# Filling a scratch tensor with pad rows: from 30 copies in the sync engine's tile loop to 8 copies on ScalarE's queue ahead of it

## The chip, the cores and the metric

The kernel runs on one core of a Trainium2 chip. The metric is device time in microseconds (us), the median of the runs of one kernel. A profiled execution gives the rows that are shown; its times are counted from the start of its span.

## The reference

A block of a perceiver-like network on `x` of 128 sequences with 32 rows of 512, all in float32:

```python
x = x + cross_attention(layernorm(x), ctx)      # ctx: 128 x 257 x 256, 16 heads of 32
x = x + self_attention(layernorm(x))            # 32 rows per sequence, 16 heads
x = x + experts(layernorm(x))                   # router, best 2 of 4 experts for every row
```

Each expert is itself an attention over the rows of a sequence that chose it, with its own weights. The rows of other experts don't take part:

```python
logits = x @ router_w + router_b
probs = softmax(logits); top2 = top_k(probs, 2)
for e in range(4):
    member = (top2 == e).any(-1)
    q, k, v = (xg @ wq[e] + bq[e]), (xg @ wk[e] + bk[e]), (xg @ wv[e] + bv[e])
    att = softmax(where(valid, q @ k.T * 0.5, -1e9))
    out += weight * ((att @ v) @ wo[e] + bo[e])
```

## The kernel before

The program has four phases, one behind the other with a barrier between them. `norm_phase` normalises `x` and makes the queries of the cross attention. `cross_phase` is the cross attention over 32 tiles of 128 rows (4 sequences each). `self_phase` is the self attention with the router, and scatters each row twice, once for each of its experts, into a scratch tensor in device memory, `rows_scratch` (`comp_d`). `moe_phase` reads that tensor in blocks of 256 rows and runs the experts.

A row of `comp_d` has `ROW` = 544 numbers, 2,176 B: 512 of data and 32 of codes. Places that no scattered row reaches must hold a pad row (zeros, two ones, a marker and an index that points nowhere), so the whole tensor is filled with pad rows before the scatter. That filling is done in `cross_phase`, from an SBUF tile `pad` of 128 partitions with one pad row each, which GpSimd writes with four memsets at the phase's start (`fill_pads`, semaphore `s_pad`). The tensor needs `REGIONS` = 17,984 rows.

`cross_phase` gives each engine a program of its own, and semaphores join them. Every engine has a function `slot(i, j)` for sequence `j` of tile `i`, and `tiles` runs it for four sequences of the first tile, a loop over tiles 1 to 30, and the last tile. The order within an engine's program is the order in the code; nothing is reordered.

- TensorE, per slot: turns the probabilities (L672), makes keys and values of the next pair of sequences in chunks (L640), the next sequence's scores into `bank_s` (L659), the sums over the values (L691), and, once per tile, the projection.
- The vector engine takes the maxima of the scores (L879) and moves values out of PSUM (L873).
- ScalarE converts the context, moves keys out (L788), takes the exponentials of the scores, which empties `bank_s` (L801), and moves half of the turned probabilities (L809). Ahead of its slots it converts the weights, the last of them `wo` (L775, called in L834), and takes the exponentials of the very first sequence (L835).
- GpSimd makes the low halves of the context and the share of the 257th context row (`tail_of`).
- The sync engine issues every load and store of the phase on its one queue: context `ct` (L495), the 257th rows' values `vl` (L499, four small DMAs for a pair of sequences), queries `qt` (L543), `xt` (L537), the store of the result (L528). The scores of a tile's first sequence wait for `qt`, which has one buffer and is loaded when the scores of the tile before have been made.

The filling copies are in the sync engine's `slot`. At `j == 1` of tiles 1 to 30, behind the load of `xt`, `fill(i - 1)` issues one DMA (L523) of `FILL` = 600 rows from 120 partitions, each partition's row five times. The four loads of `vl` come next on the same queue. The sync engine waits for all 30 copies at the phase's end (L562).

Of the kernel before, what the change touches and what calls it, by code (L numbers as in the profile page):

```python
# [15 lines left out]
F32 = mybir.dt.float32  # L16
# [8 lines left out]
P = 128  # L25
# [13 lines left out]
TILES = TOK // P  # L39
# [14 lines left out]
ROW = D + META  # L54
# [5 lines left out]
ROWS = BLOCKS * NB  # L60
COMP = ROWS + 2 * HALO
REGIONS = EXPERTS * TOK + (EXPERTS - 1) * N + 2 * HALO
FILL_P = 120
FILL = FILL_P * -(-REGIONS // (FILL_P * (TILES - 2)))
QB = P // 2
CODES = 26
WCOL = D + CODES
# [29 lines left out]
def wait(eng, seen, *waits):  # L97


    for s, value in waits:  # L100
        eng.wait_ge(s, value)
        eng.sem_inc(seen, 1)


def bc_mid(ap, n):

    return ap.unsqueeze(1).broadcast_to([ap.shape[0], n, ap.shape[1]])
# [261 lines left out]
def due(eng, s, value):  # L369

    if not isinstance(value, int) or value > 0:
        eng.wait_ge(s, value)
# [12 lines left out]
def cross_phase(nc, x_d, q_d, ctx_d, ctx_t_d, wk_d, wv_d, wo_d, bias_d, bo_d, vl_d, x1_d, comp_d):  # L385
# [4 lines left out]
    with ExitStack() as ctx:  # L390
# [35 lines left out]
        pad = sb("c_pad", [P, ROW])  # L426
# [46 lines left out]
        s_pad = sem("c_s_pad")  # L473
        s_pad_out = sem("c_s_pad_out")
# [5 lines left out]
        def tiles(eng, slot):  # L480
            for j in range(B):
                slot(0, j, first=True)
            with eng.Fori(1, TILES - 1) as i:
                for j in range(B):
                    slot(i, j)
            for j in range(B):
                slot(TILES - 1, j, last=True)
# [3 lines left out]
        @block.sync  # L491
        def _(sp):
            def load_ct(p, b):
                for s in range(PAIR):
                    sp.dma_start(ct[b][:, :, s, :], ctx_t_d[p * PAIR + s][:, :, 0:LM]).then_inc(s_ct_in[b], 16)  # L495

            def load_vl(p, b):
                for g in range(C):
                    sp.dma_start(vl[b][g * LQ:(g + 1) * LQ],  # L499
                                 vl_d[bass.ds(p * PAIR, PAIR), g * P:(g + 1) * P].unsqueeze(0)  # L500
                                 .broadcast_to([LQ, PAIR, P])).then_inc(s_vl_in[b], 16)

            sp.dma_start(end[:], ctx_d[:, LM, :]).then_inc(s_end_in, 16)
            sp.dma_start(w32[:], wk_d).then_inc(s_wk_in, 16)
            sp.dma_start(bias[:], bias_d).then_inc(s_wk_in, 16)
            load_ct(0, 0)
            sp.dma_start(v32[:], wv_d).then_inc(s_wv_in, 16)
            sp.dma_start(qt[:], q_d[:, :, 0:P]).then_inc(s_q_in, 16)
            load_ct(1, 1)
            sp.dma_start(wo32[:], wo_d).then_inc(s_wo_in, 16)  # L510
            sp.dma_start(bo[:], bo_d.broadcast_to([P, D])).then_inc(s_wo_in, 16)
            sp.wait_ge(s_k_free[0], KV0[0])
            sp.dma_start(vl_d, v_end[:]).then_inc(s_v_end_out, 16)
            sp.wait_ge(s_v_end_out, 16)
            load_vl(0, 0)
            load_vl(1, 1)
            for b in range(2):
                sp.wait_ge(s_ct_lo, b + 1)
                load_ct(2 + b, b)
            sp.wait_ge(s_pad, 4)  # L520

            def fill(n):
                sp.dma_start(comp_d[bass.ds(n * FILL, FILL)].rearrange("(k p) c -> p k c", p=FILL_P),  # L523
                             bc_mid(pad[0:FILL_P], FILL // FILL_P)).then_inc(s_pad_out, 16)

            def store(i):
                wait(sp, s_seen, (s_x1, i + 1))
                sp.dma_start(x1_d[i], x1[:]).then_inc(s_out, 16)  # L528

            def slot(i, j, first=False, last=False, near_last=False):  # L530
                m = i * B + j
                p = 2 * i + j // 2
                if j == 1:
                    if not first:
                        store(i - 1)
                        wait(sp, s_seen, (s_xb, i))
                    sp.dma_start(xt[:], x_d[i]).then_inc(s_x_in, 16)  # L537
                    if not first and not last:
                        fill(i - 1)
                if j == 2 and not last:  # L540

                    wait(sp, s_seen, (s_s, HG * (m + 2)))
                    sp.dma_start(qt[:], q_d[:, :, bass.ds(i * P + P, P)]).then_inc(s_q_in, 16)  # L543
                if j % 2 == 1 and not last:
                    wait(sp, s_seen, (s_tail, m + 1))
                    load_vl(p + 2, j // 2)
                    if not near_last:
                        wait(sp, s_seen, (s_ct_lo, p + 3))
                        load_ct(p + 4, j // 2)

            for j in range(B):
                slot(0, j, first=True)
            with sp.Fori(1, TILES - 2) as i:
                for j in range(B):
                    slot(i, j)
            for j in range(B):
                slot(TILES - 2, j, near_last=True)
            for j in range(B):
                slot(TILES - 1, j, last=True)
            store(TILES - 1)  # L560
            sp.wait_ge(s_out, 16 * TILES)
            sp.wait_ge(s_pad_out, 16 * (TILES - 2))  # L562

        @block.gpsimd
        def _(pool):
# [207 lines left out]
        def _(act):  # L773
            def w_hi(src, dst):
                nc.scalar.activation(dst[:], src[:], ACT.Copy).then_inc(s_w_hi, 1)  # L775
# [15 lines left out]
            def exps(i, j, rows, first=False):  # L791

                m = i * B + j
                b = j % 2
                if rows[0] == 0 and not (first and j < 2):
                    act.wait_ge(s_t, 2 * m - 2)
                    act.wait_ge(s_tail, m - 1)
                    act.wait_ge(s_inv, m - 1)
                for r in rows:
                    act.wait_ge(s_max, HG * m + r + 1)  # L800
                    nc.scalar.activation(probs[b][:, r, :], bank_s[r][:, 0:LK], ACT.Exp, bias=negmax[b][:, r:r + 1],  # L801
                                         accum_out=total[b][:, r:r + 1]).then_inc(s_exp, 1)
# [8 lines left out]
            def output_hi(i):  # L811
                act.wait_ge(s_ot, (i + 1) * B)
                due(act, s_proj, i)
                nc.scalar.activation(oth[0][:], ot[:], ACT.Copy).then_inc(s_o_hi, 1)
# [17 lines left out]
                keys(0, g, 0)  # L832
            act.wait_ge(s_wo_in, 32)
            w_hi(wo32, wo[0])  # L834
            exps(0, 0, range(HG), first=True)  # L835

            def slot(i, j, first=False, last=False):
# [21 lines left out]

            tiles(act, slot)  # L860
            output_hi(TILES - 1)

        @block.vector
        def _(dve):
# [1933 lines left out]
def program(nc, x, ctx, ctx_t, w, w_k, w_v, bias_p, bias_o, r_w, r_b, out):  # L2798
    x_t = x.rearrange("(t p) d -> t p d", p=P)
    out_t = out.rearrange("(t p) d -> t p d", p=P)  # L2800
    q_d = nc.dram_tensor("q_scratch", (P, C, TOK), F32).ap()
    vl_d = nc.dram_tensor("vl_scratch", (BATCH, D), F32).ap()
    x1_d = nc.dram_tensor("x1_scratch", (TILES, P, D), F32).ap()
    comp_d = nc.dram_tensor("rows_scratch", (FILL * (TILES - 2), ROW), F32).ap()
    values_d = nc.dram_tensor("values_scratch", (COMP, D), F32).ap()
    table_d = nc.dram_tensor("table_scratch", (BLOCKS, 8), F32).ap()
    expert_d = nc.dram_tensor("where_scratch", (2, BLOCKS), I32).ap()
    norm_phase(nc, "n0", x_t, None, q=(w[0], bias_p[0, :, 0], q_d))
    cross_phase(nc, x_t, q_d, ctx, ctx_t, w_k, w_v, w[1], bias_p[0], bias_o[0:1], vl_d, x1_d, comp_d)
    self_phase(nc, SELF_SCALE, w[2:6], bias_p[1], bias_o[1:2], x1_d, out_t, r_w, r_b.broadcast_to([P, EXPERTS]),  # L2810
               comp_d, table_d, expert_d)
    moe_phase(nc, EXPERT_SCALE, w[6:6 + 4 * EXPERTS].rearrange("(l m) p c n -> l m p c n", m=4),
              bias_p[2:2 + EXPERTS], bias_o[2:2 + EXPERTS].unsqueeze(1), comp_d, table_d, expert_d, values_d, out)
# [46 lines left out]
```

## Time and profile before

| | before |
|---|---|
| median of 3 runs | 3242.43 us (3241.72 to 3245.17) |
| the profiled execution | 3245.17 us, span 3243.5 us |
| TensorE busy | 3084.0 us, 95% of the span |
| vector engine, ScalarE, GpSimd busy | 1921.8, 1606.1, 1595.7 us |
| moved by DMA | 448.69 MB, 138 GB/s on average |

In the rows, PE is TensorE's matmuls and PEld its weight loads, DVE the vector engine, ACT ScalarE, POOL GpSimd; SPq and ACTq are the sync engine's and ScalarE's instruction streams where they issue DMAs. The duration of a DMA issue is the time that the issuing engine spent on that instruction, not that of the transfer. `L523` is line 523 of the kernel; a tile's buffer numbers are left out, and a prefix names the phase (`c_` is the cross phase). The phase's 32 tiles take most of the stretch from 131 to 1310 us.

### The profile page before, as it was taken

How to read it: one execution, taken by the hardware profiler on the slowest of the kernel's cores; microseconds unless marked ns; L12 is line 12 of the kernel's file. 1: busy time of each engine (PE TensorE's matmuls, PEld its weight loads, DVE VectorE, ACT ScalarE, POOL GpSimd, SP SyncE). 2: the span in 40 equal slices, each digit the busy share in tenths (PEclk: the TensorE clock that was granted, in tenths of full speed). 3: DMA queues.
4: the chain of work that ended last, by engine and by line, in shares of the span. 5: the costliest groups of instructions: out<-in, count | busy, mean ns of one | idle time of the engine just before them, and what ended most of it. 6: DMA issues, size and time to landing. Idle time of an engine off the chain costs nothing. (4 is left out here: it accounts for less than half of the span.)

```text
span 3243.5 us, 102985 instructions
## 1 busy us (share of the span) xinstructions
PE 3084.0 (95%) x40987; PEld 2515.7 (78%) x40987; DVE 1921.8 (59%) x3873; ACT 1606.1 (50%) x3283; POOL 1595.7 (49%) x1233
## 2 busy tenths in 40 slices
PE   7899999999999999599999959999999999999997
PEld 6677777777777777377877758888888888888885
DVE  5254454445445545266665647677676767777675
ACT  3354445444544454222222226666666666666663
POOL 1022222222222222345556436787777777777774
PEclk9899999999999999799999979999999999999998
DMA  4323332333333322211222147666666666666661
GB/s 168 122 63 91 107 92 87 92 108 92 86 93 108 91 85 78 85 60 68 81 92 86 55 152 247 218 208 215 206 220 216 211 214 206 230 214 213 208 210 54
DMA packets 279919, 448.69 MB, mean 138 GB/s; under 512 B 95301, under 2 KB 160966, under 8 KB 260952
## 3 DMA queue, kind: packets, MB, share of 16 engines
q1 hardware_dynamic: 258520, 380.76, 37.3%
q0 software_dynamic: 16320, 51.40, 4.2%
q10 hardware_dynamic: 4800, 12.58, 1.0%
q8 instruction: 203, 3.33, 0.4%
q14 instruction: 76, 0.62, 0.1%
HBM read 328.52 MB, written 119.25 MB: 138 GB/s over the span
## 5 line engine op out<-in xcount | busy, mean ns | idle before, releaser
L2169 POOL TENSOR_TENSOR e_w<-e_raw,e_w 128x1024 fp32r<-128x1024 f32 x272 | 649.7, 2406 | 179.8 <-ACT e_w L2457 177.9
L2256 PE MATMUL e_bank_k<-e_xt,e_w 128*128 128x256 f32 x3360 | 466.2, 289 | 2.1 <-DVE e_xt L2673 1.7
L2256 PEld LDWEIGHTS e_bank_k<-e_xt,e_w 128*128 128x128 f32 x3360 | 420.1, 190 | 17.2 <-issue 6.2
L640 PE MATMUL c_bank_k<-c_cth,c_wk 128*128 128x512 f32 x1536 | 415.1, 412 | 0.8 <-DVE c_vend L925 0.8
L640 PE MATMUL c_bank_k<-c_wv,c_cth 128*128 128x512 f32 x1536 | 413.9, 411 | 0.0
L801 ACT ACTIVATE c_probs<-c_bank_s,c_negmax 128x257 f32<-128x257 f32 x512 | 236.8, 473 | 244.9 <-DVE c_negmax L879 244.9
L873 DVE COPY c_v<-c_bank_k 128x512 f32<-128x512 f32 x256 | 177.1, 692 | 292.5 <-PE c_bank_k L640 290.7
L640 PEld LDWEIGHTS c_bank_k<-c_cth,c_wk 128*128 128x128 f32 x1536 | 271.1, 190 | 82.4 <-issue 26.4
L640 PEld LDWEIGHTS c_bank_k<-c_wv,c_cth 128*128 128x128 f32 x1536 | 269.9, 189 | 80.2 <-issue 26.0
L2514 ACT ACTIVATE e_ex<-e_ex 128x512 f32<-128x512 f32 x280 | 176.4, 631 | 257.9 <-DVE e_ex L2682 257.7
L2457 ACT ACTIVATE e_w<-e_raw 128x1024 fp32r<-128x1024 f32 x272 | 279.5, 1057 | 3.5 <-DMA e_raw<-w 2.6
L590 POOL TENSOR_TENSOR c_tail<-c_vl,c_probs 128x128 f32<-128x128 f32 x128 | 52.9, 413 | 460.2 <-ACT c_probs L801 460.2
L2680 DVE TENSOR_REDUCE e_negmax<-e_bank_s 128x4 f32<-128x512 f32 x280 | 191.4, 683 | 136.0 <-PE e_bank_s L2326 136.0
L573 POOL TENSOR_TENSOR c_cth<-c_ct,c_cth 128x1024 fp32r<-128x1024 f32 x64 | 152.9, 2390 | 240.1 <-ACT c_cth L783 240.1
L788 ACT ACTIVATE c_kt<-c_bank_k,c_bias 128x512 f32<-128x512 f32 x256 | 176.4, 689 | 137.3 <-PE c_bank_k L640 136.4
L2274 PE MATMUL e_bank_k<-e_w,e_oth 128*128 128x512 f32 x840 | 227.9, 415 | 7.6 <-POOL e_oth L2195 5.3
L2274 PE MATMUL e_bank_k<-e_w,e_xt 128*128 128x512 f32 x840 | 229.5, 409 | 0.3 <-POOL e_w L2169 0.2
L2682 DVE TENSOR_TENSOR e_ex<-e_bank_s,e_negmax 128x512 f32<-128x512 f32 x280 | 193.6, 692 | 9.6
L1316 PE MATMUL a_bank_p<-a_xn,a_w 128*128 128x512 f32 x768 | 194.0, 405 | 1.4 <-DVE a_xn L1652 1.4
L2337 PE MATMUL e_bank_t<-e_ident,e_ex 128*128 128x128 f32 x1120 | 170.5, 275 | 17.2 <-ACT e_pt L2520 14.6
L2274 PEld LDWEIGHTS e_bank_k<-e_w,e_oth 128*128 128x128 f32 x840 | 154.3, 194 | 39.6 <-issue 8.0
L879 DVE TENSOR_REDUCE c_negmax<-c_bank_s 128x1 f32<-128x257 f32 x512 | 181.4, 417 | 3.9 <-PE c_bank_s L659 0.5
(254 smaller groups left out, 5729.5 us busy)
## 6 DMA issues: line engine op xcount, KB each, us to landing
e_raw<-w SPq DMA_DIRECT2D x140, 1024.0 KB, 6.0
rows_scratch<-c_pad SPq DMA_DIRECT2D x30, 1275.0 KB
e_vw<-values_scratch SPq DMA_DIRECT2D x140, 256.0 KB, 2.9
c_ct<-ctx_t SPq DMA_DIRECT2D x128, 256.0 KB, 3.1
e_xr<-rows_scratch SPq DMA_DIRECT2D x35, 512.0 KB, 8.5
values_scratch<-e_vs SPq DMA_DIRECT2D x70, 256.0 KB, 2.0
e_bo<-bias_o SPq DMA_DIRECT2D x35, 256.0 KB, 5.8
n_x<-x SPq DMA_DIRECT2D x8, 1024.0 KB, 5.4
```

The source lines that it names most:

```text
L640: last = nc.tensor.matmul(bank_k[k][:], lhs, rhs, start=(c == 0 and q == 0), stop=(c == CC - 1 and q == 2))
L788: nc.scalar.activation(kt[b][:, g, :, 0:LM], bank_k[k][:].rearrange("p (s k) -> p s k", s=PAIR), ACT.Identity, bias=bias[:, 1, g:g + 1]).t ...
L801: nc.scalar.activation(probs[b][:, r, :], bank_s[r][:, 0:LK], ACT.Exp, bias=negmax[b][:, r:r + 1], accum_out=total[b][:, r:r + 1]).then_in ...
L873: nc.vector.tensor_copy(v[b][:, s, u, :], bank_k[k][:]).then_inc(s_k_free[k], 1)
L879: nc.vector.tensor_reduce(negmax[j % 2][:, r:r + 1], bank_s[r][:, 0:LK], X, ALU.max, negate=True).then_inc(s_max, 1)
L1316: last = nc.tensor.matmul(bank_p[k][:], lhs, rhs, start=(c == 0 and n == 0), stop=(c == C - 1 and n == 2))
L2169: nc.gpsimd.tensor_tensor(w[m][1][part], raw[m][part], w[m][0][part].bitcast(F32), ALU.subtract).then_inc(s_w_split, 1)
L2256: last = nc.tensor.matmul(bank_k[bank][:, part * NB:(part + 1) * NB], w[m][a][:, c, g * P:(g + 1) * P], xt[d][:, c, :], start=(c == 0 and ...
L2274: last = nc.tensor.matmul(bank_k[bank][:], lhs[a][:, c, cols], w[m][d][:, c, :], start=(c == 0 and q == 0), stop=(c == C - 1 and q == 2))
L2457: nc.scalar.activation(w[m][0][part], raw[m][part], ACT.Copy).then_inc(s_w_hi, 1)
L2680: nc.vector.tensor_reduce(negmax[:, r, :], bank, X, ALU.max, negate=True).then_inc(s_max, 1)
L2682: nc.vector.tensor_tensor(ex[:, r], bank, bc_last(negmax[:, r, :], P), ALU.add).then_inc(s_shift, 1)
```

## The change

The 30 copies leave the sync engine's loop. ScalarE issues eight copies in their place, behind the conversion of `wo` and ahead of the first exponentials: four quarters of the tensor, each cut into 4,480 rows (128 partitions, each partition's row 35 times) and the 16 rows that are left. ScalarE waits for `s_pad` ahead of them and for their completion at its program's end. The tensor has 17,984 rows instead of 18,000.

```diff
-FILL_P = 120
-FILL = FILL_P * -(-REGIONS // (FILL_P * (TILES - 2)))
...
         @block.sync
...
-            sp.wait_ge(s_pad, 4)
-
-            def fill(n):
-                sp.dma_start(comp_d[bass.ds(n * FILL, FILL)].rearrange("(k p) c -> p k c", p=FILL_P),
-                             bc_mid(pad[0:FILL_P], FILL // FILL_P)).then_inc(s_pad_out, 16)
...
                     sp.dma_start(xt[:], x_d[i]).then_inc(s_x_in, 16)
-                    if not first and not last:
-                        fill(i - 1)
...
-            sp.wait_ge(s_pad_out, 16 * (TILES - 2))
...
             w_hi(wo32, wo[0])
+            act.wait_ge(s_pad, 4)
+            for k in range(4):
+                lo = k * (REGIONS // 4)
+                for a, b in ((lo, lo + 4480), (lo + 4480, lo + REGIONS // 4)):
+                    rows = min(P, b - a)
+                    act.dma_start(comp_d[a:b].rearrange("(k p) c -> p k c", p=rows),
+                                  bc_mid(pad[0:rows], (b - a) // rows)).then_inc(s_pad_out, 16)
             exps(0, 0, range(HG), first=True)
...
             tiles(act, slot)
             output_hi(TILES - 1)
+            act.wait_ge(s_pad_out, 8 * 16)
...
-    comp_d = nc.dram_tensor("rows_scratch", (FILL * (TILES - 2), ROW), F32).ap()
+    comp_d = nc.dram_tensor("rows_scratch", (REGIONS, ROW), F32).ap()
```

## Rows read from the trace of the kernel before

**Rows 1.** The page: busy tenths and granted clock in 40 slices; the copy's issues.

```profile
PE   7899999999999999599999959999999999999997
...
PEclk9899999999999999799999979999999999999998
...
rows_scratch<-c_pad SPq DMA_DIRECT2D x30, 1275.0 KB
```

**Rows 2.** Windows: busy us of each engine, granted clock, DMA share, GB/s.

```profile
286.63:1258.04 971.41, 971.41 (x14256) 730.08 (x14255) 483.76 (x1215) 480.70 (x1268) 248.82 (x270) 1.00 0.33 94
```

**Rows 3.** Waits of weight loads, 286.6 to 1258 us: total, times, longest.

```profile
PEld c_bank_k L640 <- issue: 44.6, 108, 0.4
PEld c_bank_o L691 <- issue: 39.2, 108, 0.4
PEld c_bank_s L659 <- issue: 18.1, 108, 0.2
```

**Rows 4.** Line 523, the copy: issue ns min/median/max, first and last start.

```profile
L523 SPq DMA_DIRECT2D rows_scratch<-c_pad x30: 378/378/458, 215.4 to 1258.0; - x30
```

**Rows 5.** Timeline of the sync queue: start, us, line, issue, how many.

```profile
173.07 1.26 SPq L499 DMA_DIRECT2D c_vl<-vl_scratch  x3
...
215.39 0.42 SPq L523 DMA_DIRECT2D rows_scratch<-c_pad  x1
216.19 6.15 SPq L499 DMA_DIRECT2D c_vl<-vl_scratch  x4
...
1258.61 4.62 SPq L499 DMA_DIRECT2D c_vl<-vl_scratch  x3
```

**Rows 6.** Line 499, the loads of `vl`: at 172 to 176, at 215 to 223.

```profile
L499 SPq DMA_DIRECT2D c_vl<-vl_scratch x4: 317/427/428, 173.1 to 174.4; - x4
...
L499 SPq DMA_DIRECT2D c_vl<-vl_scratch x4: 347/1485/2285, 216.2 to 221.2; - x4
```

**Rows 7.** Windows while the first copy drains (columns as rows 2).

```profile
217.00:218.00 1.00, 1.00 (x6) 0.86 (x5) 0.81 (x2) 0.00 (x0) 0.00 (x1) 1.00 1.01 379
218.00:219.00 1.00, 1.00 (x8) 0.83 (x7) 0.39 (x2) 0.00 (x0) 1.00 (x1) 1.00 0.91 222
219.00:220.00 1.00, 1.00 (x6) 0.82 (x6) 0.47 (x2) 0.60 (x1) 0.27 (x1) 1.00 0.90 213
...
216.50:222.50 6.00, 6.00 (x60) 4.49 (x59) 3.15 (x8) 1.62 (x3) 1.62 (x3) 1.00 0.89 259
```

**Rows 8.** Timeline of ScalarE at the place of the change.

```profile
156.15 1.90 ACT L775 ACTIVATE c_wo<-c_wo 128x2048 fp32r<-128x2048 f32 x1
162.36 0.48 ACT L801 ACTIVATE c_probs<-c_bank_s,c_negmax 128x257 f32<-128x257 f32 x1 [4.31 <-DVE c_negmax L879]
```

**Rows 9.** Timeline of TensorE there.

```profile
161.04 0.72 PE L659 MATMUL c_bank_s<-c_kt,c_qt 32*32 32x257 f32 x32
164.35 0.66 PE L672 MATMUL c_bank_t<-c_ident,c_probs 128*128 128x128 f32 x4 [2.59 <-ACT c_probs L801]
```

**Rows 10.** Line 344, ScalarE's stores of 1 MB in the norm phase: issue ns.

```profile
L344 ACTq DMA_DIRECT2D q_scratch<-n_qt x8: 548/554/685, 37.2 to 126.0; - x8
```

**Rows 11.** Window while the first of those stores drains (columns as rows 2).

```profile
39.50:40.50 1.00, 1.00 (x6) 0.78 (x5) 1.00 (x3) 0.59 (x2) 0.00 (x0) 1.00 1.02 377
```

**Rows 12.** Window at the start of the expert phase's matmuls (columns as rows 2).

```profile
1923.65:1926.80 3.15, 3.15 (x14) 3.15 (x15) 3.15 (x3) 1.82 (x2) 0.00 (x0) 0.50 1.08 268
```

**Rows 13.** Timeline of the sync queue: the first and the third load of `qt` in the loop order.

```profile
185.89 0.54 SPq L543 DMA_DIRECT2D c_qt<-q_scratch  x1
...
259.62 0.54 SPq L543 DMA_DIRECT2D c_qt<-q_scratch  x1
```

**Rows 14.** Timeline of TensorE: the scores that wait for that third load.

```profile
265.21 0.72 PE L659 MATMUL c_bank_s<-c_kt,c_qt 32*32 32x257 f32 x32
```

**Rows 15.** Timeline of the sync queue: first and last of eleven loads at the phase's start.

```profile
131.41 0.35 SPq L503 DMA_DIRECT2D c_end<-ctx  x1
...
137.39 0.44 SPq L511 DMA_DIRECT2D c_bo<-bias_o  x1
```

## The prediction

> **What bounds the kernel now.** I read the page first. TensorE is busy for 95% of the span, and the granted clock is at full level in nearly every slice; the dips are at the joins of the phases, and the cross phase (from slice 3 on) has none after its start [rows 1]. Then I took the steady part of the cross phase by itself, from the third filling copy to the last (27 passes of the tile loop): TensorE's matmuls cover 971.41 of 971.41 us at clock 1.00, while the 16 DMA engines are at a third and ScalarE at half [rows 2]. So nothing that the sync queue does there is on the path that sets the end. The only gaps in that stretch are short ones on the weight-load side, put down to "issue" [rows 3]; the reader should keep them for the second rival.
>
> Next I read the copy itself: 30 issues of 0.38 us, 1275 KB each [rows 1, 4]. What follows it on its own queue matters more than the copy. Four small loads of `c_vl` are issued behind it. Where no copy went before, they are issued at 0.33 to 0.43 us each (three of them in 1.26 us); behind the copy the same four take 6.15 us, one of them 2.29 us alone [rows 5, 6]. The copy's own issue returned at once, but the queue then held its later issues until 222.34 us, which is when the copy's bytes were out: the DMA engines are at a share of 0.9 to 1.0 in the three microseconds from 217 [rows 7]. The last copy of the 30 shows the same hold (4.62 us for three loads) [rows 5]. A queue therefore takes a copy of this size without a wait but not what comes a few places behind it; that engine stands in its instruction stream until the copy has drained. On the sync engine this costs nothing, because [rows 2] leave no wait of TensorE.
>
> Last I read the place where the change puts the copies. ScalarE finishes the conversion of `c_wo` at 158.05 us and starts the first exponentials at 162.36 us, waiting 4.31 us for the maxima; TensorE then waits 2.59 us for those exponentials (its first turn, 164.35 us) [rows 8, 9]. This is the start of the pipeline: TensorE has done all that it can do without them.
>
> **The change, part by part.**
>
> *Removed: 30 issues of the copy, and the holds behind them.* 30 x (0.38 + 6.15 - 4 x 0.43) = 144 us of the sync engine's time [rows 4 to 6]. Price on the path: nothing, as TensorE covers all of [rows 2]. If that cover were not there it would be a gain of up to those 144 us; a gain of that kind is excluded by 971.41 of 971.41. The bytes stay the same: 17,984 rows of 2,176 B are 39.13 MB, against 30 x 1275 KB = 39.17 MB.
>
> *Moved: `s_pad` is waited for on ScalarE.* The pads are written with four memsets early in the phase; the copy on the sync queue waited for the same count. ScalarE comes to it at 158 us: nothing. The final wait for the eight copies stands behind the last `output_hi`, some 1,000 us after they drained, instead of on the sync engine: nothing.
>
> *Added: eight issues on ScalarE, in front of the first exponentials.* In order they are large, small, four times over: 4,480 rows (9.75 MB, 7.5 of the old copies) and 16 rows. The issue instructions alone: ScalarE's own 1 MB stores take 0.55 us each [rows 10], so 8 x 0.55 = 4.4 us against 4.31 us of idle time [rows 8]. If that were all, the price would be about 0.1 us.
>
> It is not all, by [rows 5 to 7]. A hold came behind 600 rows; the first large copy brings 4,480, and three more as large are behind it. So ScalarE should stand until most of the 39.13 MB have left. Behind it wait all exponentials of the first sequence, then TensorE's first turn, sums and the second sequence's scores (`bank_s` is read out by those exponentials), then the vector engine and GpSimd's `tail_of`, then the sync queue's next loads. TensorE idles for the whole hold. What it could do beforehand (eight chunks, one set of scores) is done already by 161.8 us [rows 9].
>
> How long is the hold? Two factors.
>
> (a) *The rate.* While the old copy drained, 216.5 to 222.5 us, the core moved 259 GB/s, at best 379, at the slow stretches 213 to 222 [rows 7]. ScalarE's own store of 1 MB in rows of 2,048 B ran at 377 [rows 11]. So the drain of 39.13 MB is 104 us at 377, 151 at 259, 184 at 213. I take 259: it is the same tensor, the same source tile and the same rows of 2,176 B, and the old copy held the high rate for one microsecond before it fell. The share was 0.90 and 0.91 in the slow stretches. The Trainium skill ("DMA: Bandwidth & Descriptors", section "Why a DMA increments its semaphore by 16 and not by 1") has a rule for how many of the 16 engines a copy is spread over, the largest number up to 16 that divides the slowest dimension; by it the old copy with 120 partitions used 15 and the new ones with 128 use 16. The sum by that rule would be a drain of 151 x 15/16 = 142 us, 8 us off the hold; no row here tells 15 busy engines from 16 that wait at times.
>
> (b) *The share that must have drained before ScalarE is let go.* At the least, the last large copy stands at the queue's head when its two issues are taken: 75%. At the most, like the fourth small load in [rows 5], nearly everything: 96%. I take 90%, nearer the upper end, since that load got in only at the copy's end.
>
> The first bytes of the old copy moved some 1.6 us after its issue (215.39; the rate rises to 379 at 217) [rows 5, 7]. So ScalarE is free at 158.05 + 1.6 + 0.9 x 151 = 295.6 us, and the exponentials start there instead of at 162.36: +133.2 us. TensorE then starts from a long rest. At the expert phase's start the clock was 0.50 for 3.15 us of busy TensorE, and near 1.00 in the page's slices behind that [rows 1, 12], which is 1.6 us lost; I put 2.
>
> *The tail of the drain.* The last tenth (15 us) runs beside the restarted pipeline. The tightest load there is `c_qt`: issued at 259.62, its scores start at 265.21, so 5.6 us of room [rows 13, 14]. The first such load comes 23.5 us after the first exponentials (162.36 and 185.89) [rows 8, 13], behind the tail: nothing. If ScalarE is let go earlier, the tail is longer and a load or two may come late, at most 1 or 2 us each.
>
> **Sum.** +133 + 2 = +135 us. The profiled execution took 3245.17 us (span 3243.5 and 1.7 around it), so 3380 on that execution; it lies 2.7 above the median of the three, and I forecast against the median: 3242.4 + 135 = **3378**. With the ends: 0.75 x 104 gives 3242.4 + 75.3 + 2 = 3320; 0.96 x 184 gives 3242.4 + 174 + 2 = 3418.
>
> **The rivals.**
>
> *ScalarE isn't held: no change.* For it: eleven loads went out from 131.41 to 137.83 us on the sync queue at about 0.6 us each, the last in 0.44, so a queue takes many DMAs when each puts few rows on it [rows 15]. The price is then the 0.1 us above, and the drain beside the first four or five tiles, where `c_qt` has 5.6 us of room: 3242 to 3255. Against it: four loads behind 600 rows were held, at the first copy and at the last [rows 5]. This is also what one sentence of the Trainium skill would give ("DMA: Bandwidth & Descriptors", section "Issuing engines are not separate DMA queues"): that issuing a DMA costs the sequencer's time alone, usually little beside the DMA itself. By that rule the time is about 3243. The trace agrees for the copy's own issue (0.38 us), and not for those behind it. Chance 0.11.
>
> *Faster: the copies do cost TensorE time in the loop.* The place is the weight loads' idle time "issue" in [rows 3]: 101.9 us over 27 tiles. The matmul's ends are modelled, so some of it might be real, and the copy stands in one slot of four; at most a quarter, 25 us, can be the copy's. If ScalarE isn't held as well, the time is 3217 to 3236. It decides if the gaps in the slot of the copy are longer than in the others. Against it: they come 108 times, four to a tile, none over 0.4 us. Chance 0.03.
>
> *Half a hold.* If the queue lets ScalarE go when two of the four large copies are out: 0.5 x 104 to 151 us, so 3294 to 3317. Nothing in the profile shows such room behind a large copy. Chance 0.08.
>
> *A slower drain.* 39 MB in one stretch settle at less than the 213 GB/s of the old copy's slow stretches, since the old ones had 30 us of rest between them: over 3418. Chance 0.06.
>
> **How the numbers follow.** The forecast (3320 to 3418) has 0.72. The range 3290 to 3430 takes in the half hold and the nearer part of the slow drain, and leaves out the two rivals at or under no change (0.14) and the far slow end, about 2 in 10. A measurement of this kernel tells about 0.2% (6.5 us) from no change. Faster: 0.03. Same: 0.09, most of the first rival. Slower: 0.88, the rest.
>
> **What would show it.** ScalarE's queue holds an issue of the copy for tens of microseconds, three times over, from 158 us on. TensorE has a gap of over 100 us before the first turn, put down to ScalarE's exponentials. The page's slices show 230 GB/s or more there. The tile loop keeps its 36.0 us ((1258.0 - 215.4) / 29 between the copies of before, [rows 4]), and the four `c_vl` issues are short in every tile. It is wrong if the eight issues take half a microsecond each (first rival), or if the loop gets shorter (second).

## The result and the profile after

| | before | changed |
|---|---|---|
| median | 3243.8 us (4 runs, 3241.72 to 3246.93) | 3336.84 us (4 runs, 3328.74 to 3342.98) |
| ratio, 95% interval | | 1.0285 [1.026, 1.0309] |
| the profiled execution | 3245.17 us, span 3243.5 us | 3341.65 us, span 3339.9 us |

The change costs 93 us. The page of the changed kernel shows at once where. The slices that answer to [rows 1] are the second to fourth: TensorE is at rest in the third (its digit is 0), where the core moves 400 GB/s.

```profile
PE   7709999999999999779999968999999999999997
...
PEclk9859999999999999889999979999999999999998
...
GB/s 164 152 400 80 64 55 57 62 58 57 58 61 57 58 62 57 68 53 52 111 74 72 77 96 254 201 203 216 218 199 210 221 214 204 211 220 216 213 205 64
...
rows_scratch<-c_pad ACTq DMA_DIRECT2D x4, 9520.0 KB, 32.8
```

ScalarE's timeline at the place of the change (start, us, line; the eight issues are L830) and TensorE's answer to [rows 8, 9]:

```profile
155.61 20.89 ACTq L830 DMA_DIRECT2D rows_scratch<-c_pad  x2
156.19 1.90 ACT L765 ACTIVATE c_wo<-c_wo 128x2048 fp32r<-128x2048 f32 x1
176.53 73.29 ACTq L830 DMA_DIRECT2D rows_scratch<-c_pad  x6
249.86 0.48 ACT L791 ACTIVATE c_probs<-c_bank_s,c_negmax 128x257 f32<-128x257 f32 x1 [91.78 <-issue]
```

```profile
161.09 0.72 PE L649 MATMUL c_bank_s<-c_kt,c_qt 32*32 32x257 f32 x32
251.85 1.12 PE L662 MATMUL c_bank_t<-c_ident,c_probs 128*128 128x128 f32 x4 [90.05 <-ACT c_probs L791]
```

The issues of line 830 one by one, each from a window of its own (the first large one, and then the four small ones), and the time from issue to landing:

```profile
L830 ACTq DMA_DIRECT2D rows_scratch<-c_pad x1: 450/450/450, 155.6 to 155.6; - x1
L830 ACTq DMA_DIRECT2D rows_scratch<-c_pad x1: 20398/20398/20398, 156.1 to 156.1; - x1
L830 ACTq DMA_DIRECT2D rows_scratch<-c_pad x1: 22987/22987/22987, 177.7 to 177.7; - x1
L830 ACTq DMA_DIRECT2D rows_scratch<-c_pad x1: 23530/23530/23530, 201.4 to 201.4; - x1
L830 ACTq DMA_DIRECT2D rows_scratch<-c_pad x1: 24175/24175/24175, 225.6 to 225.6; - x1
...
DMA to landing us min/median/max: 29.1/32.8/33.7
```

The reader should see that a large copy is taken at once (0.45 us for 9.75 MB) and that each 16-row copy behind one stands 20 to 24 us. Those four make 91.1 us. The large copies landed at 184.7, 209.1, 233.6 and 258.0 us, and the small ones behind them were let go at 176.5, 200.7, 224.9 and 249.8: each time some 8 us before the copy ahead had landed.

The exponentials start at 249.86 us in place of 162.36: 87.5 us late. What follows is shifted by as much and no more: the vector engine's additions that finish a tile's result run from 300.8 to 1404.6 us where they ran from 212.3 to 1316.5, so 88.5 us late at the first and 88.1 at the last of 32 (the kernel before, then the changed one).

```profile
L917 DVE TENSOR_TENSOR c_x<-c_bank_o,c_xb x32: 691/692/694, 212.3 to 1316.5; 128x512 f32<-128x512 f32 x32
...
L915 DVE TENSOR_TENSOR c_x<-c_bank_o,c_xb x32: 690/691/692, 300.8 to 1404.6; 128x512 f32<-128x512 f32 x32
```

The rest of this profile's 96 us comes in the expert phase, which took 1313 us before (1923.7 to 3236.7) and 1322 us here (the last matmuls before, then the first and the last here):

```profile
L2274 PE MATMUL e_bank_k<-e_w,e_oth x840: 387/395/776, 1981.4 to 3236.7; 128*128 128x512 f32 x168
...
L2254 PE MATMUL e_bank_k<-e_xt,e_w x3360: 274/281/582, 2011.6 to 3280.1; 128*128 128x256 f32 x198
...
L2272 PE MATMUL e_bank_k<-e_w,e_oth x840: 388/398/775, 2069.4 to 3333.4; 128*128 128x512 f32 x168
```

While ScalarE stands, the DMA engines are full. TensorE is at rest from 161.81 us, and its granted clock falls to the lower of its two levels, 1.2 GHz: 0.53 on average over the hold, and 0.50 still when TensorE starts again (columns as [rows 2]):

```profile
160.00:249.00 89.00, 1.80 (x37) 0.81 (x36) 4.79 (x7) 0.00 (x0) 0.00 (x0) 0.53 1.05 401
252.00:257.60 5.60, 5.60 (x47) 3.77 (x48) 0.70 (x2) 1.28 (x2) 0.55 (x2) 0.50 1.03 388
257.60:270.00 12.40, 12.40 (x208) 9.37 (x209) 6.55 (x18) 7.37 (x21) 3.99 (x5) 1.00 0.14 33
```

### The profile page after: what moved, and what is told of

It reads as the page before. It is cut to its first block and busy times, and to the rows that moved or that the text cites. A ratio compares the mean times of both kernels' runs of the same rounds, so it can differ in the third digit from the quotient of the medians.

```text
span 3339.9 us, 102905 instructions
## 1 busy us (share of the span) xinstructions
PE 3090.4 (93%) x40987; PEld 2519.2 (75%) x40987; DVE 1919.1 (57%) x3873; ACT 1606.4 (48%) x3283; POOL 1596.2 (48%) x1233
## 3 DMA queue, kind: packets, MB, share of 16 engines
q8 instruction: 203, 3.33, 0.4%
## 5 line engine op out<-in xcount | busy, mean ns | idle before, releaser
L662 PE MATMUL c_bank_t<-c_ident,c_probs 128*128 128x128 f32 x1024 | 154.4, 273 | 91.6 <-ACT c_probs L791 90.2
L662 PEld LDWEIGHTS c_bank_t<-c_ident,c_probs 128*128 128x128 f32 x1024 | 127.6, 141 | 127.0 <-ACT c_probs L791 90.9
```

The source lines that it names most:

```text
L662: last = nc.tensor.transpose(bank_t[:, r * P:(r + 1) * P], probs[j % 2][:, r, u * P:(u + 1) * P], ident[:])
```

## The experiments

Three theories stood against each other. A: a queue takes a copy of any size at once and holds what is issued behind it until the copy is nearly out. B: an engine is held by the bytes that it has put on its queue itself. C: the loss is the load on the DMA engines, which makes other loads late. Ratios below are to runs of the kernel before on the same chip (its median there was 3249.76 us for the first four and 3248.41 us for the last three).

**One copy, with nothing behind it.**

```diff
-            for k in range(4):
-                lo = k * (REGIONS // 4)
-                for a, b in ((lo, lo + 4480), (lo + 4480, lo + REGIONS // 4)):
+            for a, b in ((0, 64), (64, REGIONS)):
```

> The same filling from ScalarE's queue at the same place, cut otherwise: a copy of 64 rows first, then one of 17,920 rows (1,120 rows on each of 16 DMA engines). Theory A (a queue takes a copy of any size at once, and holds the issue behind it until some 64 rows per engine are left): nothing large stands ahead of an issue of ScalarE, so both issues take about half a microsecond, the first exponentials start at 162 to 164 us, and the time is 3240 to 3252 us, ratio 1.000 to 1.003. Theory B (an engine is held by the bytes that it has put on its queue itself, so the large copy holds its own issue): ScalarE stands some 90 us, 3320 to 3340 us. Theory C (the loss is the load on the DMA engines, 400 GB/s for 100 us, which makes the loads late): ScalarE isn't held, but TensorE waits for loads, 3290 us or more.

Measured: 3257.29 us, ratio 1.003 [1.0019, 1.0041]; the ratio is at the upper end of theory A's range, the time 5 us above it. Line 828 holds both issues (ns min/median/max), and ScalarE's timeline has the first exponentials at 161.01 us, waiting for the maxima as before:

```profile
L828 ACTq DMA_DIRECT2D rows_scratch<-c_pad x2: 523/970/1416, 154.2 to 154.8; - x2
```

```profile
161.01 0.48 ACT L791 ACTIVATE c_probs<-c_bank_s,c_negmax 128x257 f32<-128x257 f32 x1 [4.31 <-DVE c_negmax L875]
```

An issue of 17,920 rows takes 1.42 us at most. That rules out B, and C as the main cause: the same bytes move and some 84 of the 93 us are gone. The 0.3% that is left is a loss clear of no change, and the waits of TensorE from 164 to 300 us name most of it (the last tile's result is 9.4 us late in this profile, 1325.9 for 1316.5):

```profile
PE c_bank_s L649 <- DMA c_qt<-q_scratch: 8.0, 3, 3.1
```

Three tiles run beside the drain (379 GB/s from 160 to 278 us), and in each the scores of the next tile's first sequence wait 2 to 3 us for `qt`, the load with 5.6 us of room in [rows 13, 14]. So C has a part, 8 us, when there is work beside the drain.

The same run shows that the hold belongs to the queue and not to something that both issuing engines share. While ScalarE's large copy drains, the sync engine's queue goes on issuing: its slowest four loads of `vl` there take 4.82 us, against 1.73 at that place before.

```profile
171.72 4.82 SPq L497 DMA_DIRECT2D c_vl<-vl_scratch  x4
```

**The same two copies in the other order.**

```diff
-            for a, b in ((0, 64), (64, REGIONS)):
+            for a, b in ((64, REGIONS), (0, 64)):
```

> The two copies of the run before in the other order: 17,920 rows, then 64. Theory A: the issue of the 64 rows stands until 64 of 1,120 rows per engine are left, some 92 us as in the changed kernel, first exponentials at 250 us, 3325 to 3345 us. Theory B: the same. Theory C: as the run before, since the same bytes move at the same time.

Measured: 3337.62 us, ratio 1.0272 [1.0257, 1.0286], as the changed kernel. Line 828:

```profile
L828 ACTq DMA_DIRECT2D rows_scratch<-c_pad x2: 436/47156/93875, 155.1 to 155.6; - x2
...
DMA to landing us min/median/max: 102.1/102.6/103.2
...
rows_scratch<-c_pad ACTq DMA_DIRECT2D x1, 38080.0 KB, 102.1
```

The 17,920 rows were taken in 0.44 us and the 64 rows behind them stood 93.9 us. Against the run before, only the order of two issues differs, and 80 us hang on it. This is the plainest proof of A. It also gives the drain by itself: from issue to landing 102.1 us for the 38.99 MB of the large copy, of which the first 1.6 are latency by the prediction's working, so 388 GB/s.

**Four large copies with nothing between or behind.**

```diff
+            for a, b in ((0, 64), (64, 4544), (4544, 9024), (9024, 13504), (13504, REGIONS)):
```

> 64 rows first, then the four copies of 4,480 rows with nothing between or behind them. Theory A: each waits for the one ahead to be down to 64 rows per engine, the last one holds nothing; ScalarE is free when the third is nearly out, 157.7 + 0.0872 x (840 - 64) = 225 us, so the first exponentials come 63 us late and the time is 3304 to 3318 us. Theory B: four times the bytes count as before, 3325 us or more. Theory C: as the changed kernel, 3330 to 3340 us.

Measured: 3317.4 us, ratio 1.0203 [1.0188, 1.0218], 66 to 68 us. The last three issues take 66.71 us together and ScalarE is free at 224.75 us; 225 was worked out for that, from the pace of a row and 64 rows left on each DMA engine. So it is the copy ahead that holds, and the last one holds nobody.

```profile
157.99 66.71 ACTq L828 DMA_DIRECT2D rows_scratch<-c_pad  x3
224.75 0.48 ACT L791 ACTIVATE c_probs<-c_bank_s,c_negmax 128x257 f32<-128x257 f32 x1 [65.58 <-issue]
```

**The one copy on the sync engine's queue.**

```diff
                     sp.dma_start(xt[:], x_d[i]).then_inc(s_x_in, 16)
+                    if first:
+                        sp.wait_ge(s_pad, 4)
+                        fill()        # 64 rows, then 17,920 rows
```

> 64 rows and then 17,920 rows, issued on the sync engine's queue behind the first load of xt in place of ScalarE's. Theory A: ScalarE is free and the first tile runs on time; the sync engine's next loads (vl at 173 us, then qt at 186 us, which TensorE needs at 193 us) stand until some 250 us, so TensorE waits in the second tile instead of the first: 60 to 70 us late, 3300 to 3315 us. Theory C (bandwidth alone): as the first run. That the hold belongs to ScalarE's queue and not to the sync engine's would give no more than 10 us.

Measured: 3325.24 us, ratio 1.023 [1.0215, 1.0245], 75 us; 10 us above the forecast's upper end. The kind of loss is the forecast one. The four loads of `vl` behind the copy stand 79.88 us, `qt` is behind them, and TensorE waits for it:

```profile
157.14 2.42 SPq L522 DMA_DIRECT2D rows_scratch<-c_pad  x2
173.37 79.88 SPq L497 DMA_DIRECT2D c_vl<-vl_scratch  x4
253.37 1.26 SPq L493 DMA_DIRECT2D c_ct<-ctx_t  x2
254.74 1.30 SPq L543 DMA_DIRECT2D c_qt<-q_scratch  x1
```

```profile
264.50 1.17 PE L659 MATMUL c_bank_s<-c_kt,c_qt 32*32 32x257 f32 x32 [71.00 <-DMA c_qt<-q_scratch]
```

What the forecast missed is the way of `qt` once it is issued: 9.8 us to the scores (254.74 to 264.50). That its data comes behind the rest of the copy and the loads ahead of it on the same queue is argued only; it fits that the large copy landed at 261.0 us, after `qt` was issued. The same 39 MB cost 75 us on this queue and 8 to 10 on ScalarE's, where nothing is issued behind them. The Trainium skill says that DMAs of all issuing engines run on the same 16 DMA engines and interleave, and that issuing from several engines saves the sequencer's time only ("DMA: Bandwidth & Descriptors", section "Issuing engines are not separate DMA queues"). The trace agrees on the shared engines (8.0 us of TensorE's waits in the first experiment) and not on "only": a queue that holds a large copy keeps its own engine's later loads from being issued at all.

**The changed kernel, cut into 120 partitions.**

```diff
-                for a, b in ((lo, lo + 4480), (lo + 4480, lo + REGIONS // 4)):
-                    rows = min(P, b - a)
+                for a, b in ((lo, lo + 4440), (lo + 4440, lo + REGIONS // 4)):
+                    rows = min(120, b - a)
```

> The changed kernel with its four large copies cut to 120 partitions x 37 rows (4,440 rows, then 56), as the copies of before were cut. It asks why the old copies moved at 259 GB/s and the new ones at 400. Theory A (the cut into 120 partitions is the slow thing): 250 to 270 GB/s, a hold of some 140 us, 3375 to 3390 us. Theory B (120 partitions only leave one of 16 DMA engines out): 375 GB/s, the hold some 6 us longer than in the changed kernel, 3338 to 3348 us. Theory C (the old copies were slow because of what moved beside them in the loop): 400 GB/s and 3330 to 3343 us.

Measured: 3430.33 us, ratio 1.0567 [1.0549, 1.0584], 182 to 184 us and slower than each theory gave. The drain runs at 208 GB/s:

```profile
160.00:340.00 180.00, 2.29 (x40) 1.21 (x38) 5.00 (x7) 0.00 (x0) 0.00 (x0) 0.52 0.87 208
```

TensorE rests here too, and the copies are the same but for the cut. So the cut halves the rate, and C's reading of the old copies' 259 GB/s (other traffic) falls. One engine of 16 left out would give 375 GB/s; 120 partitions cost far more than that sixteenth. The busy share of 0.87 with half the bytes says that most of the loss is not idle engines but slower rows. In the trace's records a row takes 85 to 95 ns in the changed kernel; here a fifth of the rows do, and three quarters take 150 to 170. What slows them was not tried: the cut changes at once the partitions that are read, how the rows fall to the DMA engines, and the distance in device memory between a partition's rows (120 or 128 rows of 2,176 B).

**The kernel before, with 128 partitions in its copies.**

```diff
-FILL_P = 120
+FILL_P = 128
```

> The kernel before with 128 partitions in each of its 30 copies (640 rows in place of 600; the tensor has 19,200 rows). Theory A: the copy drains at 380 to 400 GB/s in some 3.5 us and the four loads of vl behind it take 1.7 to 4 us in place of 6.15. Theory C: as before, about 259 GB/s and 6 us. Either way TensorE covers it: the same time as before within 0.2%.

Measured: 3245.71 us, ratio 0.9992 [0.998, 1.0005]: no difference that can be told. The copy now runs at 392 GB/s in the loop, and the four loads behind it take 3.33 us in place of the 6.15 of [rows 5] (the sync queue's timeline, and a window while the copy drains):

```profile
211.53 1.50 SPq L523 DMA_DIRECT2D rows_scratch<-c_pad  x1
213.41 3.33 SPq L499 DMA_DIRECT2D c_vl<-vl_scratch  x4
```

```profile
214.00:217.00 3.00, 3.00 (x17) 2.41 (x16) 1.45 (x4) 0.60 (x1) 1.28 (x1) 1.00 1.03 392
```

That shorter hold buys nothing, which shows that the sync engine's holds in the loop were covered by TensorE.

**The changed kernel with the old size of the tensor.**

```diff
-    comp_d = nc.dram_tensor("rows_scratch", (REGIONS, ROW), F32).ap()
+    comp_d = nc.dram_tensor("rows_scratch", (REGIONS + 16, ROW), F32).ap()
```

> The changed kernel with a tensor of 18,000 rows as before (16 rows unused), so that what lies behind it in device memory stands where it stood. The profile of the changed kernel shows the first exponentials 87.5 us late and the end 96.5 us late; the expert phase took 8.7 us longer. If the smaller tensor does that: 3325 to 3332 us and an expert phase as before. If it varies by itself: 3330 to 3343 us, no different from the changed kernel.

Measured: 3336.55 us, ratio 1.0267 [1.0249, 1.0286], no different from the changed kernel (3336.84). Its expert phase took 1318 us (2011.3 to 3329.1), between the 1313 and 1322 of the two profiles. So the smaller tensor isn't the cause of the longer expert phase in the changed kernel's profile. Over the nine profiles that phase takes 1311 to 1322 us: 1311 to 1316 in the three without a long hold, 1316 to 1322 in the six with one. Whether the hold has a part in this, or the phase only varies by itself, is not shown.

```profile
L2254 PE MATMUL e_bank_k<-e_xt,e_w x3360: 274/281/582, 2011.3 to 3274.7; 128*128 128x256 f32 x198
...
L2272 PE MATMUL e_bank_k<-e_w,e_oth x840: 388/398/775, 2068.8 to 3329.1; 128*128 128x512 f32 x168
```

## Why the prediction was right, and where not

**The mechanism was right.** ScalarE stands in the issues, the exponentials wait, TensorE waits for them once for 90.05 us, and nothing else in the cross phase moves. The time of 3336.84 us is inside the range and inside the likeliest case's own 3320 to 3418, but 41 us under the forecast; and the gap of TensorE, which I had put at over 100 us, is 90.05.

**The rate was the mis-sized term.** I took 259 GB/s from the old copy's drain [rows 7] and threw out the 377 of ScalarE's own store [rows 11], because the old copy had the same tensor, source and rows. It had one thing that the new copies don't have: the cut into 120 partitions. The fifth and sixth experiments show that this cut sets the rate, 208 against 401 GB/s at one place and 259 against 392 at the other. The right row was the store's, from 128 partitions. With 102.1 - 1.6 = 100.5 us of drain for 151, the same working gives 158.05 + 1.6 + 0.9 x 100.5 = 250.1 us for the first exponentials, against 249.86 measured, and 3332 us for the forecast, against 3336.84. I had set the rule of the Trainium skill on the number of engines beside it ("DMA: Bandwidth & Descriptors", section "Why a DMA increments its semaphore by 16 and not by 1": 15 engines for 120, 16 for 128). It bears on the same difference between the two copies, but its size, a sixteenth, is not the size measured, which is a factor of nearly two.

**The share of 90% held, as a choice.** From 157.2 us (155.6 and 1.6 of latency) to the last landing at 259.3, ScalarE was let go after 92.7 of 102.1 us: 91%. I had chosen it between 75 and 96%, and what the runs show is no share: the hold ends some 8 us before the copy ahead lands, for copies of 4,480 rows and for the one of 17,920 (249.5 against 257.2 us in the second experiment). Over 100 us of drain that comes to nine tenths.

**The place of the hold.** I said that the queue would hold an issue of the copy three times over, and thought of the large ones. It was held four times, at the small copies of 16 rows behind each large one; the large ones took 0.45 to 1.2 us. The two are not the same in the sum. Three holds at the large copies alone let ScalarE go at 224.75 us, as in the third experiment; the fourth hold, of the last 16 rows, adds 24.2 us. So my share came out because that small copy stands last.

**The start.** I let ScalarE come to the copies at 158.05 us, behind the conversion of `wo`. They were issued from 155.61 us on, ahead of it and beside it: no semaphore ties them to it. So the order in the code isn't the order in which an engine's DMA issues and its computations begin. That is 2.4 us less.

**The restart.** The clock was at 0.50 for the first 5.6 us and at 1.00 behind that, where I had put 3.15 us from [rows 12]. The first tile's result is 88.5 us late where the exponentials were 87.5 late, so the restart cost 1 us net of what the kernel before lost at the same place (its clock was at 0.70 on average from 164.3 to 170 us), against the 2 that I put.

**What was costed at nothing was nothing.** The 30 copies and the holds behind them: the loop's pace stays (from the first to the last of the 32 results it takes 1103.8 us after and 1104.2 before), and the sixth experiment halves the holds at no change. `s_pad` and the final wait don't show. The tail of the drain beside the restarted pipeline doesn't either; with the whole drain there, as in the first experiment, its price is the 8.0 us of `qt`, by the load that the prediction had named, and 2 to 3 us for each of three tiles where it had said 1 or 2.

**The rivals.** "ScalarE isn't held" falls for the change, and is what the first experiment makes true by the order of two issues; its ratio of 1.003 is then, on the prediction's median, 3252 us, in the upper half of the 3242 to 3255 that the rival gave. "The copies cost TensorE time in the loop" falls by the 1103.8 us of the loop without copies against 1104.2 with them. The half hold and the slower drain didn't come; a drain below 213 GB/s is what the changed kernel would have had with 120 partitions (208).

No version here beats the kernel before: its filling costs nothing that can be measured, so the most that another place could do is to be as good, as the one with 128 partitions in the loop is. Whether the first experiment's 8 us go when `qt` has a second buffer was not tried.

## What to carry to other kernels

Issuing a DMA was cheap here, even one of 39 MB (0.4 to 1.4 us), unless a large copy stood ahead of it on its queue; then the issuing engine stood in its program until that copy was nearly out. So ask of a bulk copy what is issued behind it on the same queue, and put it last there; two issues in the wrong order cost 80 us here. And when a transfer's rate is taken from a row, take the row with the same cut over partitions, not the one with the same tensor.

## What the runs showed of the hardware

- A copy of 39 MB was taken by the queue in 0.44 to 1.42 us; the issue behind it stood 93.9 us. Behind large copies the hold ended 7.7 to 8.7 us before the copy ahead had landed, whether that had 4,480 rows or 17,920. The third experiment's working with 64 rows left on each DMA engine gave 225 us, and 224.75 was measured. What sets the limit stays open. Behind a copy of 600 rows, some 40 for each engine, the first of the four loads was issued in 0.35 us and the second stood 2.29 [rows 6]; a store and the load of `xt`, issued 1 to 2 us ahead of the copy, were on that queue too, so a count over all that is on the queue isn't ruled out. The Trainium skill ("Perfetto Trace Analysis", section "DMA Instruction — HWDGE (DVE, Sync)") says that the profile's window of such an instruction ends with the sequencer's part and leaves the data's movement out, which the pair 0.44 and 102.1 us shows.
- The same rows of 2,176 B left SBUF at 401 GB/s in copies cut to 128 partitions and at 208 in copies cut to 120; the cause below the cut stays open.
- ScalarE's DMA issues began ahead of its own conversion of `wo`, which stands before them in its program (155.61 against 156.19 to 158.09 us), and ran beside it.
